# A sampling loop with half-height products, and smaller rearrangements around it

### What is the reference?

```python
# the layer that the change touches most, and the four behind it (weights shortened)
x_proj = x @ w_in + b_in
x1 = depthwise_conv3x3(x, dw_w) + dw_b
x1 = gelu(layer_norm(x1) * ln_g + ln_b)
offset = x1 @ w_off + b_off                                   # 8 groups x 9 points x 2
mask = softmax((x1 @ w_msk + b_msk).reshape(n, H, W, G, P), axis=-1)
loc = (ref[:, :, None, :] + pts[None, None, :, :] * OS).reshape(1, H, W, G * P * 2)
loc = loc + offset * OS / snorm
sampled = _grid_sample_nhwc(img, grids)                       # bilinear: four taps a point
out = (sampled * m[..., None]).sum(2)
return out @ w_out + b_out

x = x + _L0_conv_ref(_gn(x), ...)        # the sampling above, x is 8 x 16 x 16 x 32
x = _L1_conv_ref(x, ...)                 # 1x1 and 3x3 convolutions, batch norms, hard swish
t = _to_tokens(x)                        # 8 x 256 tokens x 32
t = t + _L2_attn_ref(_ln_t(t), ...)      # causal linear attention
t = t + _L2_ffn_ref(_ln_t(t), ...)       # spectral filters over the tokens (a causal convolution)
t = t + _L3_attn_ref(_ln_t(t), ...)      # softmax attention
t = t + _L3_ffn_ref(_ln_t(t), ...)       # top 2 of 8 experts
```

### What was edited?

- **Sampling loop.** The image is laid out anew, so that rows_sum has 64 partitions of input a product rather than 128: two products, for four groups each, stand on the two halves of the array, and each fills all 128 output rows (two channels of four groups). A chunk still has 12 such products and 4 output banks. VectorE multiplies two banks (1,024 columns) in one instruction. The row weight is now the smaller of two clipped ramps that TensorE makes (4 replicate products a chunk, on two strips of the array, where there were 3); ScalarE clips one ramp and takes two absolute values, GpSimd turns the latter into tents (two new instructions a chunk), VectorE takes maximum and minimum in one. The casts of points move to ScalarE, and the softmax steps are cut to one image each.
- **Output projection.** Done for each image inside the loop rather than for all eight behind it.
- **Spectral weights.** Mixed in fewer steps; their split into high and low parts is done in eight pieces in the loop rather than at once behind the convolutions.
- **Prelude.** Four of the nine depthwise taps stay on TensorE, five go to VectorE. GpSimd computes only the first image's low part before the first points are split.
- **Convolutions and norms.** The residual sum is made beside the next product, which takes its two terms one after the other, squares go to ScalarE, and small additions are folded into the square root's bias.
- **Token shifts.** The four shifted copies of the tokens came from a transpose of a fourfold copy and shifted reads; now 88 small products with a shifted identity place them.

```diff
+        PE_TAPS = 4
...
+            image_rest(0)
+            pool.wait_ge(first_parts, 1)
+            for b in range(1, 4):
+                image_rest(b)
             for q, (b, k) in enumerate(chunks):
 
                 w = CHUNKS[k][1]
+                for half in range(2):
+                    tent = tent_x[:, q % NBUF, half, 0:w]
+                    pool.wait_ge(dist_x_ready, 2 * q + half + 1)
+                    nc.gpsimd.tensor_scalar(tent, tent, -1.0, 1.0, ALU.mult, ALU.add).then_inc(tent_ready, 1)
                 pool.wait_ge(mhat_hi_ready, q + 1)
                 if q >= NBUF:
-                    pool.wait_ge(s1_ready, GC * (q - NBUF + 1))
...
+                if q - AHEAD in TAPS_SPLIT_AT:
+                    pool.wait_ge(taps_hi_ready, TAPS_SPLIT_AT.index(q - AHEAD) + 1)
+                    nc.gpsimd.tensor_tensor(taps_piece(taps_lo, q - AHEAD), taps_piece(taps[:], q - AHEAD),
+                                            taps_piece(taps_hi[:].bitcast(F32), q - AHEAD), ALU.subtract).then_inc(taps_lo_ready, 1)
...
-            pool.wait_ge(taps_hi_ready, 1)
-            nc.gpsimd.tensor_tensor(taps_lo, taps[:], taps_hi[:].bitcast(F32), ALU.subtract).then_inc(taps_lo_ready, 1)
...
-            V.tensor_tensor(dw_taps, e_("centre").unsqueeze(1).broadcast_to([P, NP, P]),
-                            e_("dw_w").unsqueeze(2).broadcast_to([P, NP, P]), ALU.mult).then_inc(dw_taps_ready, 1)
+            V.tensor_tensor(dw_taps[:, 0:PE_TAPS], e_("centre").unsqueeze(1).broadcast_to([P, PE_TAPS, P]),
+                            e_("dw_w")[:, 0:PE_TAPS].unsqueeze(2).broadcast_to([P, PE_TAPS, P]), ALU.mult).then_inc(dw_taps_ready, 1)
...
+            step(V.tensor_scalar(dw_part, tap_rows(PE_TAPS), e_("dw_w")[:, PE_TAPS:PE_TAPS + 1], None, ALU.mult))
+            for p in range(PE_TAPS + 1, NP):
+                last = V.scalar_tensor_tensor(dw_part, tap_rows(p), e_("dw_w")[:, p:p + 1], dw_part, ALU.mult, ALU.add)
+                if p < NP - 1:
+                    step(last)
+            last.then_inc(dw_part_ready, 1)
...
+            def tent_y(q):
                 w = CHUNKS[chunks[q][1]][1]
-                dve.wait_ge(hat_y_ready, q + 1)
+                dve.wait_ge(rep_ready, 2 * q + 2)
+                dve.wait_ge(above_ready, q + 1)
                 if q >= 2:
                     dve.wait_ge(mhat_lo_ready, q - 1)
-                V.tensor_tensor(mhat[:, q % 2, 0:w], hat_y[:, 0:w], PS[:, REP_M, 0:w], ALU.mult).then_inc(mhat_ready, 1)
-
-            def times_hat_x(q, c):
+                V.scalar_tensor_tensor(mhat[:, q % 2, 0:w], PS[:, REP_M, 0:w], 0.0, above[:, 0:w],
+                                       ALU.max, ALU.min).then_inc(mhat_ready, 1)
+
+            def times_tent_x(q, k):
                 w = CHUNKS[chunks[q][1]][1]
-                dve.wait_ge(s1_ready, GC * q + c + 1)
-                V.tensor_tensor(prod[:, q % 2, c, 0:w], PS[:, S1 + (GC * q + c) % NS1, 0:w], hat_x[:, q % NBUF, 0:w],
-                                ALU.mult).then_inc(prod_ready, 1)
...
-                sign, n = divmod(i, NI)
-                if i < 2 * NI:
-                    dve.wait_ge(m_loaded[i % 2], 16 * NI * (i // 2 + 1))
...
+            def residual(b):
+                bq, b2 = divmod(b, B2)
+                ch, cols = slice(bq * C, (bq + 1) * C), slice(b2 * T, (b2 + 1) * T)
+                dve.wait_ge(y_ps, b + 1)
+                V.scalar_tensor_tensor(yA[ch, cols], PS[ch, TR, cols], d_("b_out")[ch], xA[ch, cols],
+                                       ALU.add, ALU.add).then_inc(y_ready, 1)
...
+            def tent_parts(q):
                 w = CHUNKS[chunks[q][1]][1]
-                act.wait_ge(rep_ready, q + 1)
-                if q >= 1:
-                    act.wait_ge(hat_y_ready, q)
-                A.activation(abs_y[:, 0:w], PS[:, REP_Y, 0:w], ACT.Abs).then_inc(abs_y_read, 1)
-                act.wait_ge(abs_y_read, q + 1)
+                act.wait_ge(rep_ready, 2 * q + 1)
                 if q >= 1:
                     act.wait_ge(mhat_ready, q)
-                A.activation(hat_y[:, 0:w], abs_y[:, 0:w], ACT.Relu, bias=1.0, scale=-1.0).then_inc(hat_y_ready, 1)
-
-            def column_hats(q):
-                w = CHUNKS[chunks[q][1]][1]
-                if q >= 1:
-                    act.wait_ge(hat_x_ready, q)
-                A.activation(abs_x[:, 0:w], PS[:, REP_X, 0:w], ACT.Abs).then_inc(abs_x_read, 1)
-                high_part(q)
-                act.wait_ge(abs_x_read, q + 1)
+                A.activation(above[:, 0:w], PS[:, REP_M, 0:w], ACT.Relu).then_inc(above_ready, 1)
                 if q >= NBUF:
-                    act.wait_ge(prod_ready, GC * (q - NBUF + 1))
-                A.activation(hat_x[:, q % NBUF, 0:w], abs_x[:, 0:w], ACT.Relu, bias=1.0, scale=-1.0).then_inc(hat_x_ready, 1)
+                    act.wait_ge(prod_ready, 4 * (q - NBUF + 1))
+                for half in range(2):
+                    act.wait_ge(rep_ready, 2 * q + half + 1)
+                    A.activation(tent_x[:, q % NBUF, half, 0:w], PS[:, REP_X, 0:w], ACT.Abs).then_inc(dist_x_ready, 1)
 
             def high_part(q):
                 w = CHUNKS[chunks[q][1]][1]
...
-            for p in range(NP):
-                i, j = divmod(p, 3)
-                last = M.matmul(PS[:, 3, :], dw_taps[:, p], xn_pad[:, :, i:i + H, j:j + W], start=(p == 0), stop=(p == NP - 1))
-            last.then_inc(centre_ps, 1)
+            for p in range(PE_TAPS):
+                M.matmul(PS[:, 3, :], dw_taps[:, p], tap_input(p), start=(p == 0), stop=False)
+            keep_clock(1)
+            pe.wait_ge(dw_part_ready, 1)
+            M.matmul(PS[:, 3, :], e_("centre"), dw_part_2, start=False, stop=True).then_inc(centre_ps, 1)
 
             keep_clock(3)
...
-            def replicate(q):
+            def replicate(q, second):
                 b, k = chunks[q]
                 o, w = CHUNKS[k]
-                pe.wait_ge(rows_ready, len(TRP) * b + (o + w - 1) // (4 * T) + 1)
-                if q >= 1:
-                    pe.wait_ge(mhat_ready, q)
-                    pe.wait_ge(abs_y_read, q)
-                    pe.wait_ge(abs_x_read, q)
-                for bank, name in ((REP_Y, "y"), (REP_X, "x"), (REP_M, "m")):
-                    last = M.matmul(PS[:, bank, 0:w], s_(name)[0:ROWS, :], rows[:, b % 2, o:o + w], start=True, stop=True)
-                last.then_inc(rep_ready, 1)
-
-            def rows_sum(q, c):
-                b, k = chunks[q]
-                w = CHUNKS[k][1]
-                n = GC * q + c
-                if n >= NS1:
-                    pe.wait_ge(prod_ready, n - NS1 + 1)
-                o = PS[:, S1 + n % NS1, 0:w]
-                M.matmul(o, img_hi[:, b, c, :], mhat_hi[:, q % NBUF, 0:w], start=True, stop=False)
-                M.matmul(o, img_lo[:, b, c, :], mhat_hi[:, q % NBUF, 0:w], start=False, stop=False)
-                if c == 0:
-                    pe.wait_ge(mhat_lo_ready, q + 1)
-                M.matmul(o, img_hi[:, b, c, :], mhat_lo[:, q % NBUF, 0:w], start=False, stop=True).then_inc(s1_ready, 1)
+                if second:
+                    pe.wait_ge(above_ready, q + 1)
+                    pe.wait_ge(dist_x_ready, 2 * q + 1)
+                else:
+                    pe.wait_ge(rows_ready, len(TRP) * b + (o + w - 1) // (4 * T) + 1)
+                    if q >= 1:
+                        pe.wait_ge(mhat_ready, q)
+                        pe.wait_ge(dist_x_ready, 2 * q)
+                M.matmul(PS[:, REP_M, 0:w], s_(("above", "below")[second])[0:M_ROWS, :], rows[0:M_ROWS, b % 2, o:o + w],
+                         start=True, stop=True)
+                M.matmul(PS[:, REP_X, 0:w], s_(("x0", "x1")[second])[X_ROW:LANES, :], rows[X_ROW:LANES, b % 2, o:o + w],
+                         start=True, stop=True).then_inc(rep_ready, 1)
+
+            def rows_sum(q, k):
+                b = chunks[q][0]
+                w = CHUNKS[chunks[q][1]][1]
+                terms = ((img_hi, mhat_hi), (img_lo, mhat_hi), (img_hi, mhat_lo))
+                for i, (image, points) in enumerate(terms):
+                    if k == 0 and i == 2:
+                        pe.wait_ge(mhat_lo_ready, q + 1)
+                    for half in range(2):
+                        if i == 0 and q >= 1:
+                            pe.wait_ge(prod_ready, 4 * (q - 1) + 2 * k + half + 1)
+                        g = slice(half * P // 2, (half + 1) * P // 2)
+                        last = M.matmul(PS[:, SUM + 2 * k + half, 0:w], image[g, b, k, :], points[g, q % NBUF, 0:w],
+                                        start=(i == 0), stop=(i == 2))
+                        if i == 2:
+                            last.then_inc(s1_ready, 1)
...
+            def project(b):
+                bq, b2 = divmod(b, B2)
...
+                for o in range(0, CHUNK, T):
+                    last = M.matmul(PS[bq * C:(bq + 1) * C, TR, b2 * T:(b2 + 1) * T], w_out[:],
```

(152 more changed lines are left out.)

540 lines of the change are left out of this document (306 added, 234 removed).

### What did one profiled run look like?

One profiled execution on the slowest core, in us unless ns is written; L12 is line 12 of the kernel. 1 busy time (PEld: TensorE's weight loads), 2 busy tenths in 40 slices (PEclk: granted clock), 3 DMA queues, 4 the chain that ended last, 5 costly groups with the idle time before them and its releaser, 6 DMA issues.

```text
span 403.0 us, 5914 instructions
## 1 busy us (share of the span) xinstructions
PE 369.6 (92%) x2212; PEld 264.1 (66%) x2212; DVE 261.4 (65%) x451; ACT 191.7 (48%) x357; POOL 91.9 (23%) x70
## 2 busy tenths in 40 slices
PE   8992799799999999999999997989399999999996
PEld 8561456356455555656565556768399999979886
DVE  4358389888999856666666624345926981545676
ACT  2372766658576675867767510017000621167220
POOL 5046245563224222231313206000700000000000
PEclk9996689999999999999999999999756999899999
DMA  7222100002330000010000108900000000000000
GB/s 276 79 26 69 35 1 2 0 2 87 97 116 18 0 28 26 2 46 2 26 28 9 39 0 211 124 11 2 0 0 2 0 2 2 0 2 0 2 0 28
DMA packets 24396, 14.08 MB, mean 35 GB/s; under 512 B 20720, under 2 KB 21872, under 8 KB 24112
## 3 DMA queue, kind: packets, MB, share of 16 engines
q1 hardware_dynamic: 24368, 13.70, 13.5%
HBM read 11.20 MB, written 2.49 MB: 34 GB/s over the span
## 4 chain that ended last, share of the span: by engine, by line
PE 66%; DVE 21%; ACT 7%; issue 3%; SPq 2%; DMA 1%; DVEq 0%; POOL 0%; ACTq 0%; POOLq 0%
PE PS L1117 8%; PE PS L1130 7%; PE PS L1308 7%; PE PS L1121 6%; PE PS L1118 6%; PE PS L1038 6%; PE PS L1107 5%; DVE prod L569 4%; PE PS L1186 3%; DVE q_sel L689 2%; PE PS L1263 2%; PE PS L1172 2%; DVE mhat L564 2%; PE PS L1370 2%; PE PS L1095 1%
## 5 line engine op out<-in xcount | busy, mean ns | idle before, releaser
L569 DVE TENSOR_TENSOR prod<-PS,hat_x 128x512 f32<-128x512 f32 (+1 forms) x160 | 96.0, 632 | 15.6 <-PE PS L1121 15.1
L422 POOL TENSOR_TENSOR mhat_lo<-mhat,mhat_hi 128x512 fp32r<-128x512 f32 (+1 forms) x40 | 49.0, 1226 | 122.1 <-ACT mhat_hi L923 102.8
L1117 PE MATMUL PS<-mhat_hi,img_hi 128*128 128x512 f32 (+1 forms) x160 | 71.0, 444 | 1.5 <-DVE prod L569 1.1
L1121 PE MATMUL PS<-mhat_lo,img_hi 128*128 128x512 f32 (+1 forms) x160 | 60.8, 380 | 0.0
L1118 PE MATMUL PS<-mhat_hi,img_lo 128*128 128x512 f32 (+1 forms) x160 | 60.7, 379 | 0.0
L1117 PEld LDWEIGHTS PS<-mhat_hi,img_hi 128*128 128x128 f32 x160 | 30.6, 191 | 41.4 <-DVE prod L569 24.5
L1038 PE MATMUL PS<-idle 128*128 128x128 f32 x360 | 51.4, 303 | 1.0 <-POOL idle L408 1.0
L1038 PEld LDWEIGHTS PS<-idle 128*128 128x128 f32 x360 | 49.2, 217 | 3.4 <-issue 2.2
L564 DVE TENSOR_TENSOR mhat<-hat_y,PS 128x512 f32<-128x512 f32 (+1 forms) x40 | 25.3, 632 | 35.1 <-ACT hat_y L905 35.1
L1130 PE MATMUL PS<-prod,deform 128*32 128x512 f32 (+1 forms) x320 | 39.2, 562 | 1.7 <-ACT x_tok L929 1.1
L901 ACT ACTIVATE abs_y<-PS 128x512 f32<-128x512 f32 (+1 forms) x40 | 22.2, 554 | 31.6 <-PE PS L1107 31.6
(11 more groups left out here) (275 smaller groups left out, 552.4 us busy)
## 6 DMA issues: line engine op xcount, KB each, us to landing
img<-m_plus_dram SPq DMA_DIRECT2D x16, 128.0 KB, 2.8
img<-m_minus_dram SPq DMA_DIRECT2D x16, 128.0 KB, 2.8
taps<-taps_dram SPq DMA_DIRECT2D x16, 120.0 KB, 4.4
cblock<-cblock_dram SPq DMA_DIRECT2D x1, 1585.5 KB, 10.0
mix<-mix_dram SPq DMA_DIRECT2D x1, 1462.0 KB, 7.1
taps_dram<-img SPq DMA_DIRECT2D x4, 256.0 KB, 2.1
taps_dram<-img SPq DMA_DIRECT2D x4, 224.0 KB, 2.3
deform<-deform_dram SPq DMA_DIRECT2D x1, 788.5 KB, 6.4
```

What stands on the lines that cost most here:

```text
L422: nc.gpsimd.tensor_tensor(mhat_lo[:, q % NBUF, 0:w], mhat[:, q % 2, 0:w], mhat_hi[:, q % NBUF, 0:w].bitcast(F32), ALU.subtract).then_inc(m ...
L569: V.tensor_tensor(prod[:, q % 2, c, 0:w], PS[:, S1 + (GC * q + c) % NS1, 0:w], hat_x[:, q % NBUF, 0:w], ALU.mult).then_inc(prod_ready, 1)
L1117: M.matmul(o, img_hi[:, b, c, :], mhat_hi[:, q % NBUF, 0:w], start=True, stop=False)
L1121: M.matmul(o, img_hi[:, b, c, :], mhat_lo[:, q % NBUF, 0:w], start=False, stop=True).then_inc(s1_ready, 1)
```

### How fast was the old version?

| what | value |
|---|---|
| median of 3 runs | 404.24 us |
| span of the profiled execution | 403.0 us |
| first rows_sum product of the loop starts | 44.20 us |
| last columns_sum of the loop starts | 236.90 us |
| shift of the tokens: transposes start | 312.72 us |
| spectral filter products start | 317.20 us |
| PE busy in the span | 369.6 us (92%) |
| DVE busy | 261.4 us (65%) |
| ACT busy | 191.7 us (48%) |
| POOL busy | 91.9 us (23%) |

### What did the forecast say?

The prediction took the order of work with hand-overs, not one engine, to bound the loop. Its sum, 404 - 36 - 6 - 7.4 - 3.5 - 4.5 + 9, is 356 us; it said 358, 338 to 380 in 8 of 10 cases.

### Faster or slower?

New time over old: 0.8784, so faster.

The kernel with the change takes 354.78 us (median of 4 runs, 353.52 to 355.32), against 404.06 us for the kernel before (402.74 to 405.19). The ratio is 0.8784, with a 95% interval of 0.875 to 0.8818: faster by 12%. The profiled execution has a span of 351.4 us, where it was 403.0. Some executions of one kernel are slower than the rest, and the times and ratios here are those of the fast ones: that leaves three of eight for the kernel with both products of a pair on one half of the array, whose eight ran from 396.3 to 411.5 us, and all the executions of every other kernel.

A forecast was written before the change was run, and what follows sets the result against it.

The forecast's parts named there:

- The main cause: Sampling loop: row products on the two array halves run side by side, so 12 cost 1.4 us a chunk, not 2.8.
- The wide multiplication of VectorE: Sampling loop: VectorE's four multiplications of 0.69 us become two of an estimated 1.25 us.
- The chunk: Sampling loop: a full chunk takes about 4.1 us with hand-overs, where it took about 5.1; no engine's sum above 3.7.
- the image: Sampling loop: an image takes 19.5 us instead of 24.0, and the loop gives back 36 us.
- the projection: Output projection, counted as a gain of 3.5 us.
- The stand of VectorE: Behind the loop: VectorE's 8.07 us instruction takes 0.68 alone, beside GpSimd's 8.27 us split of the weights; 7.4 us go.
- The shift by 88 products: Token shift: 176 passes at 0.07 to 0.11 us are 12 to 19 us, where 4.6 stood; 9 us lost.
- The prelude: Before the loop: gives 6 us; taps go from 8.0 to 3.5 us, and GpSimd no longer slows the points' first split.
- The convolutions and the norm behind them: Convolutions and norms together, counted as a gain of 4.5 us.
- The strongest rival: No gain: loop about 25 us an image, plus the shift's loss, 407 us; chance of slower overall 0.05.
- The rival's first half: Sampling loop: half-height products run one after another, so four replicate products lengthen TensorE's chunk to 5.3 us.
- The second half: Sampling loop: GpSimd's tents take 1.3 us each, or hold VectorE up as in the 8.07 us case.

### Why was the prediction right, and where its steps were not?

**The total.** 358 us was forecast, 354.8 us measured. The forecast of a clear gain was right, and its main reason too. That the total is so close is luck: the loop gave 21.5 us where 36 were forecast, the stretch behind it 20.7 where the terms add up to 6.4, two misses of about 14 us on opposite sides.

**The main cause was named rightly.** The forecast said that two 64-row products on the two halves of the array run side by side. They do, a pair every 0.23 us. It is the main cause of the measured outcome: with both products of a pair forced onto one half of the array, all else as changed, the kernel took 400.1 us instead of 354.8, ratio 0.989 to the kernel before, and an image took 26.0 us instead of 21.2. About 38 us of that are the 4.8 us in each of eight images, taken at full clock; in the kernel's one trace the rest lies where TensorE was granted a lower clock. Without the pairs the change would have gained about 1%. The wide multiplication of VectorE (1,024 columns at once) is not a cause of that size: cut in two it cost 2.6 us.

**The chunk was sized rightly, the image was not.** The forecast had 4.1 us a full chunk, set by hand-overs and not by an engine; the trace has 3.9 to 4.2 us for three of an image's four full chunks, and 5.5 us for the one with the projection. But it had 19.5 us an image and 36 us of gain in the loop, and measured were 21.2 us and 21.5 us. The step that failed is the projection: it was counted as 3.5 us gained behind the loop, and as nothing inside. Inside, with its residual sum and the waits for both, it costs 1.15 us an image: without it for the first seven images an image took 20.0 us, and the kernel 350.7 us (4.0 us less and not 8: in the trace it was 6.0 us ahead at the first spectral product, and 3.3 us of that went again at a lower clock). In the other place that was tried it costs as much: put one chunk later the kernel took 356.1 us, since the long chunk moved along. In the chain that ended last its 0.86 us stand between the column sums and the steps for the next row weight. Of the other 0.5 us an image the trace shows the place: the forecast's 19.5 us leave 3.1 us for the chunk of 256 columns (19.5 - 4 x 4.1), and it takes 3.7. Why it takes that, and why the first images are slower (22.2 and 21.7 us), is not settled by a run.

**The stand of VectorE was named rightly and sized at half.** The forecast gave 7.4 us for the 8.07 us instruction of VectorE beside GpSimd's subtraction, which splits the spectral weights. With the subtraction put back behind the convolutions the kernel took 369.1 us, 14.4 us more. The missed half is the clock: TensorE idled for 6.5 us and then ran at 1.2 GHz through the attention (granted clock 0.59 over 23 us from just before the wait to its end, 0.50 behind the wait; 1.00 after the change). The kernel before has the same clock, 0.59, in its attention; the forecast counted the wait and left out what it does to the products behind it.

**The shift by 88 products was forecast wrongly, on the wrong side.** It was to cost 9 us, by 0.07 to 0.11 us a pass, set against 0.12 us (1.91/16) of a full-width product. A pass takes 0.031 us (73 passes in 2.23 us), and the stretch took 4.1 us instead of 4.5 (the forecast's 4.6). The four copies go to four quarters of the array, and 0.031 is a quarter of 0.12, so they seem to run side by side; no run put them on one quarter. The forecast counted on parallel quarters in the column sums and did not do so here.

**The smaller terms.** The prelude gave 8.0 us where 6 were forecast: taps 8.0 to 3.6 us on TensorE, and the two casts in the split of the first points 1.33 to 0.39 us each, with GpSimd now waiting until that split is done. The convolutions and the norm behind them gave 3.0 us (1.7 of them from one instruction of 2.02 us beside GpSimd's fills, which is now 0.29), the projection behind the loop 2.8. The norm between attention and shift took 6.7 us instead of 7.75, although a table load of 1.28 us came onto its chain with the squares on ScalarE. That gain belongs to the stand of VectorE as well: with the split put back alone the norm took 8.0 us, as the idle products ahead of the shift run at the lower clock (8.2 us for 48 of them, 8.1 in the kernel before, 5.6 after the change).

**The strongest rival** was 407 us: pairs one after another and GpSimd in the way. The forecast's other terms with 25 us an image give 400 us; 407 leaves out the 7.4 us of the stand. The rival's first half is what the kernel with both products on one half of the array shows; that its 400.1 us match is no sign for the sum, as the shift's loss did not come and the attention gave more. The second half did not come: tents of 512 columns took 0.62 us each and not 1.3.

### What carries over to other kernels?

When an engine that works in program order is on the hand-over chain, work moved into the loop can cost its length and more, although the engine shows idle time (here 1.15 us an image for 0.86 us of products, in both places tried); count it there, not only where it leaves. Price a wait of some microseconds on TensorE's feeders with the clock behind it: here 8 us of standing cost 14 us, 6.5 of them as a wait and most of the rest as products at the lower clock. And when products use a part of the array, look in the trace for the same kind of part before giving them the time of whole ones.

### What did the runs show of the hardware that was not expected?

- Products with 32 output columns on four quarters of the array, 128 columns of moving data, went at 0.031 us a pass, against about 0.12 us for whole ones of that size (48 passes of the idle product in 5.60 us).
- TensorE's clock fell to the lower level behind a wait of 6.5 us and stayed there for the rest of the attention, although TensorE was busy for 14.2 of those 14.3 us by its modelled ends (granted 0.50), in the kernel before and in the one with the split put back alike.
- In its one trace, of an execution of 403.6 us, the kernel with both products of a pair on one half of the array was granted less clock at the loop's start (36 to 60 us) than the kernel after, 0.51 against 0.86, with TensorE busy for 23.4 of 24 us there against 19.0. A product takes about twice as long at the lower level, so the busy time is partly the clock's own effect. What decided the clock, no run here tells.
